# Graph stack: the last output unit's rest and three norms in the second block, last tiles of a pair copied by ScalarE, last batch finished in two pieces

## The diff under test

It has four parts. The last output unit's bias, leaky step and residual, which stood at the end of the first block, are moved to the start of the second. The norm of pair 1 is moved there too, so that the second block holds those of pairs 1 to 3, each begun a slot earlier than before; ScalarE does its share of them ahead of its other work of the slot in period 0. For pairs 0 to 2 of the edge attention the first half of the last tile is copied by ScalarE in place of VectorE. The last batch's elu, norm and store are done in two pieces, tiles 0 to 5 and then tiles 6 and 7, in place of one; the last piece's slot is one earlier. The buffer `y` and the bias (`out_bias`) are allocated outside both blocks.

```diff
-def attention_stream(nc, k, x, adj, Wh, bh, W_out, b_out, x_cur, weights_t):
+def attention_stream(nc, k, x, adj, Wh, bh, W_out, b_out, x_cur, weights_t, y, bias):
...
-    NORM_FROM = {GRAPH_FROM: 0, GRAPH_FROM + 3: 1}
+    NORM_FROM = {GRAPH_FROM: 0}
...
                     exponent(early(p))
-                if p % STEPS_IN == 0 and kind(p // STEPS_IN - 3) == OUTPUT:
+                if p % STEPS_IN == 0 and kind(p // STEPS_IN - 3) == OUTPUT and p // STEPS_IN - 3 < U - 1:
...
                                        ALU.is_equal, ALU.mult).then_inc(floor_l_in, 1)
-                if j == 3 and kind(u - 2) == OUTPUT:
+                if j == 3 and kind(u - 2) == OUTPUT and u - 2 < U - 1:
                     output(u - 2)
-                if j == 1 and kind(u - 3) == OUTPUT:
+                if j == 1 and kind(u - 3) == OUTPUT and u - 3 < U - 1:
...
-    FINISH_ODD = (20, 20, 20, 18)
-    norm_from = {n: (0, n + 2) for n in range(2)}
+    FINISH_ODD = (20, 20, 20, 17)
+    norm_from = {n: (0, n + 1) for n in range(PAIRS - 1)}
     norm_from.update({SLOTS * p + SLOTS - 1: (1, p) for p in range(PAIRS)})
     norm_from.update({passing_start(p) + 5 * STEPS - 1: (2, p) for p in range(PAIRS)})
-    norm_from.update({edge_start(U // 2) + TILES_FROM + (FINISH_ODD[U // 2] if U % 2 else 10): (3, U) for U in range(B)})
+    pieces = [(U, 0, NT) for U in range(B - 1)] + [(B - 1, 0, NT - 2), (B - 1, NT - 2, NT)]
+    norm_from.update({edge_start(U // 2) + TILES_FROM + (15 if end < NT else FINISH_ODD[U // 2] if U % 2 else 10): (3, n)
+                      for n, (U, _, end) in enumerate(pieces)})
...
-            return x_cur[:, :, n, :], [s[:, i % 2, 0:NT] for s in (total, var, std)], attended[:, n % 2]
+            U, first, end = pieces[n]
+            return x_cur[:, first:end, U, :], [s[:, i % 2, first:end] for s in (total, var, std)], attended[:, U % 2, first:end]
...
-            for b in range(B):
-                sync.wait_ge(normed[3], b + 1)
-                sync.dma_start(out[b].rearrange("(t p) c -> p t c", p=P), x_cur[:, :, b, :]).then_inc(stored, 16)
-            sync.wait_ge(stored, 16 * B)
+            for n, (b, first, end) in enumerate(pieces):
+                sync.wait_ge(normed[3], n + 1)
+                sync.dma_start(out[b].rearrange("(t p) c -> p t c", p=P)[:, first:end], x_cur[:, first:end, b, :]).then_inc(stored, 16)
+            sync.wait_ge(stored, 16 * len(pieces))
...
             def turn_x(p):
-                wait_count(pe, normed[0], p - 1)
+                wait_count(pe, normed[0], p)
...
                 if kind == 1:
                     wide_taken(dve, "y", n, 2 * NT - 1)
+                if kind == 0 and n == PAIRS - 1:
+                    dve.wait_ge(y_added, 1)
                 dve.tensor_reduce(sums, X, AX.X, ALU.add).then_inc(summed, 1)
...
-            def finish(U):
-                thin_taken(dve, "back", TPH * (U + 1) - 1)
-                dve.wait_ge(elu_in, U + 1)
-                dve.scalar_tensor_tensor(out=elu[:, :, :], in0=attended[:, U % 2], scalar=0.0, in1=elu[:, :, :],
+            def finish(n):
+                U, first, end = pieces[n]
+                own = slice(first, end)
+                thin_taken(dve, "back", TPH * U + end // 2 - 1)
+                dve.wait_ge(elu_in, n + 1)
+                dve.scalar_tensor_tensor(out=elu[:, own, :], in0=attended[:, U % 2, own], scalar=0.0, in1=elu[:, own, :],
                                          op0=ALU.max, op1=ALU.add).then_inc(elu_sum, 1)
-                dve.wait_ge(elu_sum, U + 1)
-                place = x_cur[:, :, U, :]
-                dve.scalar_tensor_tensor(out=place, in0=elu[:, :, :], scalar=-1.0, in1=place,
+                dve.wait_ge(elu_sum, n + 1)
+                place = x_cur[:, own, U, :]
+                dve.scalar_tensor_tensor(out=place, in0=elu[:, own, :], scalar=-1.0, in1=place,
                                          op0=ALU.add, op1=ALU.add).then_inc(x_sum, 1)
-                dve.wait_ge(x_sum, U + 1)
+                dve.wait_ge(x_sum, n + 1)
...
                 for e, j in edge_steps(slot):
                     if 0 <= j < TILES:
-                        take_tile(TILES * e + j, 0)
+                        if e == PAIRS - 1 or j < TILES - 1:
+                            take_tile(TILES * e + j, 0)
                         if e == PAIRS - 1:
                             take_tile(TILES * e + j, 1)
...
+            def norms(slot):
+                if slot - 1 in norm_from:
+                    square(*norm_from[slot - 1])
+                if slot - 2 in norm_from:
+                    root(*norm_from[slot - 2])
+
+            def last_leaky():
+                act.wait_ge(y_biased, 1)
+                act.activation(y[:, :, :], y[:, :, :], ACT.Prelu, alpha=LEAK_HEADS).then_inc(y_leaky, 1)
...
-            def finish(U):
-                thin_taken(act, "back", TPH * (U + 1) - 1)
-                act.activation(elu[:, :, :], attended[:, U % 2], ACT.Relu, scale=-1.0).then_inc(negative, 1)
-                act.wait_ge(negative, U + 1)
-                act.activation(elu[:, :, :], elu[:, :, :], ACT.Exp, scale=-1.0).then_inc(elu_in, 1)
-
+            def finish(n):
+                U, first, end = pieces[n]
+                own = slice(first, end)
+                thin_taken(act, "back", TPH * U + end // 2 - 1)
+                act.activation(elu[:, own, :], attended[:, U % 2, own], ACT.Relu, scale=-1.0).then_inc(negative, 1)
+                act.wait_ge(negative, n + 1)
+                act.activation(elu[:, own, :], elu[:, own, :], ACT.Exp, scale=-1.0).then_inc(elu_in, 1)
+
+            last_leaky()
...
                 c, (prepared, stage), (m, r, part, half, starts) = cheb_pair(period), preparing(slot), passing_part(slot)
+                if period == 0:
+                    norms(slot)
...
                 for e, j in edge_steps(slot):
                     if e < PAIRS - 1 and 0 <= j < TILES:
-                        take_tile(TILES * e + j)
+                        if j == TILES - 1:
+                            take_tile(TILES * e + j, 0)
+                        take_tile(TILES * e + j, 1)
                 if prepared is not None and stage == 0:
...
                     take_first(c, s - 1)
-                if slot - 1 in norm_from:
-                    square(*norm_from[slot - 1])
-                if slot - 2 in norm_from:
-                    root(*norm_from[slot - 2])
+                if period:
+                    norms(slot)
...
+            pool.tensor_tensor(y[:, :, :], y[:, :, :], out_bias[:, :].unsqueeze(1).broadcast_to([P, NT, C]),
+                               ALU.add).then_inc(y_biased, 1)
             pool.memset(wn2[:, :], 0.0).then_inc(cleared, 1)
             pool.memset(w2[:, :], 0.0).then_inc(cleared, 1)
             pool.memset(a4[:, :], 0.0).then_inc(cleared, 1)
             pool.memset(ones[:, :], 1.0).then_inc(cleared, 1)
+            pool.wait_ge(y_leaky, 1)
+            pool.tensor_tensor(x_cur[:, :, B - 1, :], x_cur[:, :, B - 1, :], y[:, :, :], ALU.add).then_inc(y_added, 1)
```

More of the change, by code:

```diff
@@ L206, in attention_stream @@
         gram, head_b = sb("gram", [P, HEADS // 2, 2, C]), sb("head_b", [P, HEADS])
-        bias = sb("bias", [P, C])
         x_t = sb("x_t", [P, 2, N])
@@ L218, in attention_stream @@
         values = sb("values", [P, 2, NT, C])
-        y = sb("y", [P, NT, C])
         paired = sb("paired", [P, NT, 2, C])
@@ L682, in _, with late_layers @@
                                        ALU.is_equal, ALU.mult).then_inc(floor_l_in, 1)
-                if j == 3 and kind(u - 2) == OUTPUT:
+                if j == 3 and kind(u - 2) == OUTPUT and u - 2 < U - 1:
                     output(u - 2)
-                if j == 1 and kind(u - 3) == OUTPUT:
+                if j == 1 and kind(u - 3) == OUTPUT and u - 3 < U - 1:
                     residual(u - 3)
-def late_layers(nc, k, x_cur, graph_t, space, out, embedding, weight, bias, value, W1, b1, W2, b2, W, a):
+def late_layers(nc, k, x_cur, graph_t, space, y, out_bias, out, embedding, weight, bias, value, W1, b1, W2, b2, W, a):
     SLOTS = 22
@@ L784, in late_layers @@
         cleared, emb_in, w_in, mp_in, edge_in = (sem(name) for name in ("cleared", "emb_in", "w_in", "mp_in", "edge_in"))
+        y_biased, y_leaky, y_added = sem("y_biased"), sem("y_leaky"), sem("y_added")
         mask_in, biased, v_copied, v_in, b2_in, kept = (sem(name) for name in (
@@ L1373, in take_destinations, with take_tile @@
                 wide_taken(act, "dst", 2 * e + 1)
-            def take_tile(T):
+            def take_tile(T, g):
                 Q = T // 2
-                bank, free = thin_filled(act, "tile", T, 1)
+                bank, free = thin_filled(act, "tile", T, g)
                 if T % 2 == 0 and Q >= 2:
                     thin_filled(act, "mix", Q - 2)
-                act.activation(quarter_row(Q, 1)[:, :, at(0, T % 2, P)],
+                act.activation(quarter_row(Q, g)[:, :, at(0, T % 2, P)],
```

(6 more changed lines are left out.)

## The computation

```python
def reference(x, adj, ...):
    x = _layernorm(x + _L0_gnn_ref(x, adj, ...))   # 8 heads and an output head of h.h^T attention, leaky_relu
    x = _layernorm(x + _L1_gnn_ref(x, adj, ...))   # Chebyshev orders 0 to 2, weights of each node
    x = _layernorm(x + _L2_gnn_ref(x, adj, ...))   # three rounds of message passing
    x = _layernorm(x + _L3_gnn_ref(x, adj, ...))   # attention by edge scores, elu
    return x

def _layernorm(x, axis=-1, eps=1e-05):
    m = jnp.mean(x, axis=axis, keepdims=True)
    v = jnp.var(x, axis=axis, keepdims=True)
    return (x - m) / jnp.sqrt(v + eps)
```

## The kernel as it stood

| | |
|---|---|
| median of 3 runs | 2648.74 us (2648.65 to 2649.03) |
| the profiled execution | 2649.41 us |
| its span | 2647.6 us, 37278 instructions |
| mean granted TensorE clock | 0.983 |
| PE busy | 2544.5 us (96%) |
| DVE busy | 2066.3 us (78%) |
| ACT busy | 1680.7 us (63%) |
| POOL busy | 1170.4 us (44%) |

### Its profile

One profiled execution on the slowest core, in us unless ns is written; L12 is line 12 of the kernel. 1 busy time (PEld: TensorE's weight loads), 2 busy tenths in 40 slices (PEclk: granted clock), 3 DMA queues, 4 the chain that ended last, 5 costly groups with the idle time before them and its releaser, 6 DMA issues. The chain is left out here.

```text
span 2647.6 us, 37278 instructions
## 1 busy us (share of the span) xinstructions
PE 2544.5 (96%) x13307; PEld 1290.0 (49%) x13307; DVE 2066.3 (78%) x3211; ACT 1680.7 (63%) x3052; POOL 1170.4 (44%) x382
## 2 busy tenths in 40 slices
PE   7999999999999999999999999999899999998886
PEld 4545455454545455545454545445434445444454
DVE  6988888898889888888888988987474546457357
ACT  5777777777777777777777777776201144244475
POOL 4555565566556556656555655555410100100100
PEclk8999999999999999999999999999899999999998
DMA  3000000000000000000000000000100000000000
GB/s 108 13 13 10 12 9 9 13 5 13 13 9 9 13 9 9 9 13 13 9 13 13 9 13 11 11 9 1 28 1 1 0 1 1 4 5 5 5 5 13
DMA packets 106635, 30.47 MB, mean 12 GB/s; under 512 B 96150, under 2 KB 97238, under 8 KB 106454
## 3 DMA queue, kind: packets, MB, share of 16 engines
q1 hardware_dynamic: 106454, 28.08, 5.0%
HBM read 25.70 MB, written 2.36 MB: 11 GB/s over the span
## 5 line engine op out<-in xcount | busy, mean ns | idle before, releaser
L681 POOL TENSOR_SCALAR st_floor_l<-st_tiles 128x1024 bf16<-128x1024 f32 x288 | 1045.5, 3630 | 746.4 <-DVE st_tiles L439 746.4
L566 ACT ACTIVATE turned<-st_turn 128x512 f32<-128x512 f32 x1152 | 595.2, 603 | 409.0 <-PE st_turn L339 408.9
L439 DVE TENSOR_TENSOR st_tiles<-st_S,graph 128x1024 f32<-128x1024 f32 x576 | 680.7, 1214 | 195.2 <-PE st_S L329 195.2
L559 ACT ACTIVATE st_tiles<-st_tiles,st_neg_max 128x1024 f32<-128x1024 f32 x576 | 661.4, 1161 | 27.5 <-DVE st_neg_max L452 27.5
L339 PEld LDWEIGHTS st_turn<-ident,st_tiles 128*128 128x128 f32 x4608 | 493.6, 141 | 255.8 <-issue 151.7
L339 PE MATMUL st_turn<-ident,st_tiles 128*128 128x128 f32 x4608 | 578.4, 279 | 4.2 <-ACT st_tiles L559 3.8
L329 PE MATMUL st_S<-st_x_t,st_q 64*128 64x512 f32 x2048 | 512.3, 619 | 5.0 <-DVE st_tiles L439 3.6
L362 PE MATMUL st_mix<-turned,x_cur 128*64 128x512 f32 x2048 | 492.9, 602 | 0.0
L452 DVE CUSTOM_DVE_ANT_0 st_tiles<-st_tiles,st_floor_l 128x1024 f32<-128x1024 f32 x288 | 351.7, 1221 | 0.0
L452 DVE CUSTOM_DVE_ANT_0 st_tiles<-st_tiles,st_floor_e 128x1024 f32<-128x1024 f32 x288 | 351.3, 1220 | 0.0
L362 PEld LDWEIGHTS st_mix<-turned,x_cur 128*64 128x64 f32 x2048 | 129.4, 136 | 318.8 <-issue 318.5
(11 more groups left out here) (173 smaller groups left out, 2106.7 us busy)
## 6 DMA issues: line engine op xcount, KB each, us to landing
st_scale<-st_scratch SPq DMA_DIRECT2D x128, 128.0 KB, 3.2
graph<-in_adj SPq DMA_DIRECT2D x8, 512.0 KB, 7.8
x_cur<-in_x SPq DMA_DIRECT2D x8, 256.0 KB, 4.8
out<-x_cur SPq DMA_DIRECT2D x8, 256.0 KB, 2.6
la_w<-in_L_gnn_weight SPq DMA_DIRECT2D x6, 256.0 KB, 4.4
st_scratch<-st_row_inv SPq DMA_DIRECT2D x64, 4.0 KB
st_head_w<-in_L_gnn_Wh SPq DMA_DIRECT2D x2, 256.0 KB, 4.0
st_out_w<-in_L_gnn_W_out SPq DMA_DIRECT2D x1, 256.0 KB, 10.0
```

The costliest lines, as they stand in the source:

```text
L439: dve.tensor_tensor(tiles[:, t % RING, :], S[:, slot, :], k["graph"][:, i, :], ALU.mult).then_inc(taken[slot], 1)
L559: act.activation(tiles[:, t % RING, :], tiles[:, t % RING, :], ACT.Exp, bias=neg_max[:, u % 4, i:i + 1], scale=-1.0, accum_out=row_sum[:, ...
L566: act.activation(weights_t[:, u % 2, g * TPH:(g + 1) * TPH, at(0, i, P)], bank.rearrange("p (t n) -> p t n", t=TPH), ACT.Copy).then_inc(fr ...
L681: pool.tensor_scalar(floor_l[:, p % 2, :], tiles[:, late(p) % RING, :], 0.0, NEG_HEADS, ALU.is_equal, ALU.mult).then_inc(floor_l_in, 1)
```

## On the chip

Faster: a run takes 0.59% less time than it did.

The changed kernel took 2632.55 us (median of 4 runs, 2631.78 to 2636.4) against 2648.89 us (2648.65 to 2650.49) before: a ratio of 0.9941 with a 95% interval of 0.9929 to 0.9952, which is 16.3 us less by the medians and 15.6 us by the ratio. The forecast was 2638.0 us, between 2634.0 and 2642.0. Measured a second time, later and beside another execution of the kernel before, the same kernel took 2635.32 us (2632.93 to 2636.9) against 2650.33: a ratio of 0.9942 (0.9925 to 0.9959), or 15.0 us less by the medians. The saving is nearly the same both times, and larger than the 10.7 us forecast.

The account below looks back on a forecast made before the run. The prediction took each of three places to be bounded by the chain ending last there; 6.9 + 1.2 + 1.6 + 1.0 = 10.7 us, from 2648.7 to 2638.0 us, between 2634.0 and 2642.0.

Parts of the forecast that it names:

- the handover: Between the first and second blocks: moving one norm and three steps takes 6.9 us off the chain before TensorE restarts.
- The end: From the last tile's scaling to the store: two pieces save 0.6 us and a smaller store 0.4, together 1.0 us.
- The gain behind the handover: Start of the second block: eight transposes and what follows run quicker without TensorE's idle time before them, a guessed 1.2 us.
- the norm between the periods: Row sum to variance at period boundaries: ScalarE's eviction ends VectorE's wait for the last tile, 0.8 us at each of two.
- the two pieces: Last batch: operations on two tiles are some 3.5 us shorter, but the first norm delays the last scaling; 0.6 us gained.
- the smaller store: Store at the kernel's end: storing a smaller last part saves 0.4 us.
- The rival: Moved norms hold TensorE's banks about 5 us, first piece's norm costs 3 us net: 2648.5 us; within 0.2% had 0.08.

## Looking back

### Why the prediction was too high

The main cause of the measured outcome is that TensorE idled less at three places. In the profiles the start of the fourth period gave 7.4 us, by one copy that ScalarE took over from VectorE; the handover between the blocks gave 6.8 us, by the moved rest of the last output unit and the moved norm; and period 0 gave 3.3 us, of which 2.8 by ScalarE's new order. The end gave 1.4 us. Losses of 4.0 us, mostly of TensorE's clock, stand against that. The net is 14.9 us, without 2.6 us in the first block that the second profile of the same kernel did not show; the medians gave 16.3 us, and 15.0 when both kernels were timed again. Against the 10.7 us forecast the boundary was 5.8 us too small and period 0 2.1 us, the end 0.4 us too small and the handover 0.1 too large, and the losses of 4.0 us were not forecast: 4.2 us in all.

**The handover was right.** It was read as a chain: product, norm in the way, two readings, then bias, leaky step and residual; without the norm and the three steps 6.9 us shorter. It measured 6.79 us (9.46 to 2.67), and 6.77 to 6.79 in the four other profiles that had it. (The end of the two readings was worked out 0.14 us too early: 0.76 us after 1862.18 is 1862.94, not 1862.8, and the term would have been 6.75.)

**The gain behind the handover was right in sign, and its reason and size were wrong.** The prediction guessed 1.2 us from a TensorE that is quicker without the idle time. The eight transposes did fall from 1.94 to 1.06 us, that is 0.9, but only 0.4 of it was left at the start of the first-order product (4.18 us after the transposes' start before, 3.74 after), because the next transposes waited 1.33 us for a DMA in place of 0.57. Yet 3.3 us came, since TensorE's 3.57 us of idle time before the second-order product fell to 0.79. With only ScalarE's order in period 0 changed, the idle time was 0.79 too, period 0 was 1.75 us shorter, and the kernel took 0.9987 of the time before (0.9977 to 0.9996). The prediction never looked at that wait, though the change to ScalarE's order is in the diff.

**The failed step is the norm between the periods: 0.8 us at each of two boundaries.** It priced ScalarE's copies by the norm's own chain at the fourth period's end, 5.9 us from sum to variance. It took part of that time for a wait of VectorE for the last tile. There was none: VectorE made a copy and eight accumulations in it, 3.7 us, and the chain did not get shorter (5.94 us before, 5.95 us after). What the copy freed was not the norm but TensorE, which needed the PSUM bank that VectorE had not emptied. It had waited 5.55 us for that at the start of the fourth period. With this one copy given to ScalarE in the kernel before, nothing else changed, the stretch fell from 176.85 to 169.47 us and the kernel to 0.9962 of its time (0.9948 to 0.9976). With all copies given back in the changed kernel the wait was 5.54 us again and the stretch 177.42 us. So the term was 7.4 us at one boundary, by another mechanism, and more than four times the 1.6 us forecast for both. That is what the copy gives at its place. Over the whole changed kernel the three copies gave less, 2.9 us by the profiles without the first block and 2.6 us by the ratios of times (0.9951 without them, 0.9941 with them, the intervals overlapping).

**At the other boundary the copy was worse than useless.** The wait for VectorE's copy was there too, at pair 1's last tile, 5.91 us, but TensorE's next large piece of work, the message passing, waited for a norm, and started 10.44 us after that norm's sum whether VectorE made the copy or ScalarE. With ScalarE copying for pair 0 alone the kernel took 2630.57 us, where the full change beside it took 2635.32; the two ratios were 0.9924 (0.9909 to 0.9939) and 0.9942 (0.9925 to 0.9959), so that this gain is likely by the times, and shown in one stretch: the matmuls behind the wait took 10.13 us at full granted clock in place of 12.50 at 0.81. In all eight profiles they took 12.50 to 12.67 us where ScalarE made the copy and 10.13 to 11.81 where VectorE did, 11.56 in the kernel before. The Trainium skill, "TensorE: Matmul & The Clock Gate", section "What's actually happening", says that the clock is given by how busy TensorE has been of late. By that rule, the trace agrees: in the 10.44 us ahead of them TensorE had been busy 1.97 us where the clock was 0.79 to 0.81, 4.64 to 4.87 us where it was 0.86 to 0.87, and 5.58 us where it was 1.00. No run held the work fixed and varied the clock alone, so that the one causes the other is argued. At pair 2's last tile the copy cost another 0.4 us.

**The end was right in the two pieces and too small in the store.** The prediction took 0.6 us for the two pieces and 0.4 for the smaller store; the profiles show 0.46 and 0.94. No run had the two pieces alone; with the copies given back, the kernel took 2637.75 us with the pieces and 2638.39 without, too close to tell. The shorter operations saved 3.4 us from the last scaling on, and the first piece's norm ahead of it in VectorE's order gave 2.9 of them back.

**The rest.** The rival, in which the moved norms hold up TensorE's banks and the first piece delays the last tiles so that nothing is gained, did not come: only a little of it did, at the end. Against the gains stand 1.7 us in the stretch ahead of the first edge scores, where the granted clock was 0.77 in place of 0.88 after the same 3.85 us of idle time, and 2.4 us in the three stretches after the edge scores of pair 1. How far the first depends on the change is open: the kernel with only pair 0's copy had the same stretch of 121.16 us with the old handover. The last edge attention was 2.5 to 2.9 us shorter in both kernels without any of ScalarE's copies and with the handover, at a clock of 1.00 in place of 0.91. That is the largest part of why giving the copies back cost some 3 us and not 8. What sets the clock at that point was not tried.

The time of 2632.55 us lies 1.45 us below the range. The last product of the first block started anywhere between 1857.94 and 1862.34 us in eight profiles, the changed kernel near both ends; timed again on the chip with the two latest starts, the same kernel took 2635.32 us, inside the range. The range left no room for that. With the three copies given back the kernel took 2637.75 us, at the middle of the range (beside a kernel before that took 1.6 us more than in the first measurement), so that the largest miss, the boundary's term, and the scatter of the first block together put the time outside it.

### What to carry to other kernels

Before pricing an eviction that moves to another engine, look at who waits for its PSUM bank, at each place where it occurs: the wait stands in the row of the matmul behind it, and not in the chain of the engine that is relieved. A wait that is removed pays only if the large piece of work behind it does not wait for something else; where it does, work brought forward leaves TensorE idle just before that work, and here the large piece then ran at a granted clock of 0.79 to 0.81. And what a part gives at its place is not what it gives to the kernel: 8 us at the place were some 3 us over the whole. Last, a change of one engine's order within a slot deserves its own look at every engine that waits for it.

### What the hardware showed unexpectedly

- The same kernel's first block, some 1860 us of the same instructions, ended 3.96 us apart in two profiles, and nearly the whole difference was there by TensorE's 100th matmul (37.23 and 41.10 us). In the Trainium skill, "TensorE: Matmul & The Clock Gate", section "What's actually happening", the moment at which the clock rises after a start varies from run to run. The granted clock of the first 30 us varied from 0.77 to 1.00 over the eight profiles, but did not by itself order them by time.
- GpSimd's addition of the output bias (128x512) took 2.10 us in the kernel before, where VectorE's scaling by the norm's root ran beside it (VectorE 1865.36 to 1866.57), and 1.27 to 1.28 us in the second block, beside VectorE's sum. The residual's addition of the same size took 1.26 us with VectorE idle, and 1.60 to 1.61 where VectorE's centring ran beside its first 0.5 us. What made the difference was not tried.
- In the changed kernel the 64 KB store landed in 1.6 us, the 192 KB one in 2.4 and the 256 KB ones in 2.6 us (median).
